# The down product ahead of the next expert's gate and up products, in a mixture-of-experts phase on one core

## The chip, the core and the metric

The kernel runs on one core of one Trainium2 chip. The metric is the device time of one execution in microseconds (us). The kernel before the change has a median of 1230.93 us over three runs (1230.57 to 1232.11).

## The reference, cut to what matters

The whole program is a small language-model tower: token embedding, four attention-like blocks, a small expert layer, a 16-head attention layer, and at the end a layer with 64 experts. The change touches that last layer only. Each of 2048 tokens picks 8 experts; what is computed for the rows of the experts is

```python
xe = jnp.zeros((E, CAP, H), x.dtype).at[sorted_e, pos].set(tok_sorted, mode='drop')
h = jax.nn.silu(jnp.einsum('ech,efh->ecf', xe, w1)) * jnp.einsum('ech,efh->ecf', xe, w3)
ye = jnp.einsum('ecf,ehf->ech', h, w2)
...
out = jax.ops.segment_sum(vals * flat_w[:, None], flat_t, num_segments=T)
```

with E = 64 experts, CAP = 256 rows each, H = 256 and 128 hidden units. The products with w1 and w3 are called gate and up here, the one with w2 is the down product. The last line adds each expert's weighted rows into the rows of their tokens.

## The kernel before, in words

Three phases follow one another: `core_phase` (embedding, blocks, small expert layer), `attention_router_phase` (attention, the shared expert, the routing; it also scatters the tokens' rows into `xe` in HBM, 256 places for each expert), and `experts_phase`. The change lies in `experts_phase`, in the function `body` of TensorE (line 2540).

Only experts that some token chose are worked on. The first 16 (EARLY) have their weights in SBUF before the phase begins, in parts of `left`, `right` and `qn`; later ones are loaded into `x_wt`, a ring of four. All engines run the same steps s = 0, 1, 2, ..., the first 18 written out (`for s in range(EARLY + 2)`), the rest in the loop of `expert_steps`, which goes on by halves of four steps while there are chosen experts left. One step handles three experts at three stages:

- TensorE, `body(s, l)`: four transposes of the rows of expert s into `pX[s % 2]` (L2545, semaphore `s_t`); gate and up products of expert s - 1 into `pU` (L2559, eight matmul passes, `s_u`), after the weights and `s_xt` have come; down product of expert s - 2 into `pY` (L2568, four matmul passes, `s_y`), after the hidden values of that expert (`s_hd`) and after ScalarE has emptied `pY` of the expert two before (`s_ye`).
- ScalarE: copies `pX` to `x_rowsT` (L2582, `s_xt`); sigmoid of the gate product of expert s - 1 (L2586, `s_sg`; the profile calls its output `a_ET`, whose memory it shares); then scales the down product of expert s - 2 into `x_ye` (L2592, two instructions, `s_ye`). This order is written out and the change leaves it as it is.
- VectorE: first `addressed(s, l)`, which waits until the rows of expert s have come and the sums of expert s - 4 have landed (`s_ad`), then copies the places and shares of expert s out of the rows (L2644, L2645, `s_hm`). After that sgg and hid, the two multiplications for expert s - 1 (L2653, L2655), which end with `s_hd`.
- GpSimd (POOL): for expert s - 2, waits for `s_ye` and for the landing of the expert two before (which went to the same target), then issues two indirect DMAs (L2509) that add 128 rows each. Even experts add into `out`, odd ones into `odd`; at the end `odd` is added to `out` by four DMAs (L2522).
- SyncE issues loads: rows of an expert four ahead (L2446, after `s_t` and `s_hm` of the expert whose place they take), and weights (L2452, after `s_y` of the expert whose place they take). They follow one another in one queue.

```python
def body(s, l):                       # ScalarE, L2579
    act.wait_ge(s_t, i0 + s + 1)
    ... rowsT of s                    # L2582
        act.wait_ge(s_u, i0 + e + 1)
        ... sigmoid of s - 1          # L2586
        act.wait_ge(s_y, i0 + e + 1)
        ... ye of s - 2               # L2592
```

Of the kernel before, what the change touches and what calls it, by code (L numbers as in the profile page):

```python
# [13 lines left out]
P = 128  # L14
T = 2048
D = 256
KD = D // P
# [1466 lines left out]
SPE = CAP // P  # L1484
# [3 lines left out]
HID = 128  # L1488
# [840 lines left out]
RINGX = 4  # L2329
# [18 lines left out]
def expert_steps(eng, chosen, body):  # L2348

    with eng.Fori(EARLY // RINGX, NEXP // RINGX) as l:  # L2350
        with eng.If(chosen > RINGX * l):
            for s in range(2, 2 + RINGX // 2):
                body(s, l)
            with eng.If(chosen > RINGX * l + RINGX // 2):
                for s in range(2 + RINGX // 2, 2 + RINGX):
                    body(s, l)
                eng.nop()
            eng.nop()


def experts_phase(nc, ctx0, g, a):
# [3 lines left out]
    with ctx:  # L2365
        def sb(name, shape, dt=F32):
            return ctx.enter_context(nc.sbuf_tensor(name, shape, dt))

        def pb(name, shape, dt=F32):
            return ctx.enter_context(nc.psum_tensor(name, shape, dt))  # L2370

        def sem(name):
            return ctx.enter_context(nc.semaphore(name))
# [22 lines left out]
        hid = sb("x_hid", [P, RINGX, CAP])  # L2396
# [3 lines left out]
        pY = [pb(f"x_pY{i}", [P, SPE, D]) for i in range(2)]  # L2400
# [23 lines left out]
        s_hd = sem("x_hidden_ready")  # L2424
        s_y = sem("x_down_done")
        s_ye = sem("x_ye_ready")
# [3 lines left out]
        def early_one(e, l):  # L2430
            return isinstance(l, int) and e < EARLY

        def weights_of(e, l):
            return ahead[e] if early_one(e, l) else wt[:, e % RINGX, :]

        def load_chosen(eng):
            eng.wait_ge(s_tb, 1)
            return eng.value_load(counts[0:1, 0:1], min_val=EARLY, max_val=NEXP)  # L2438
# [86 lines left out]
        @block.tensor  # L2525
        def _(pe):
            def listed(s):
                if s == 0:
                    pe.matmul(pC[:, 0, :], taken[:, :], ones_b[:, :], start=True, stop=True).then_inc(s_c, 1)
                if s == 2:  # L2530
                    pe.wait_ge(s_cb, 1)
                    pe.matmul(pC[:, 1, :], before[:, :], chosen_b[:, :], start=True, stop=True)
                    pe.matmul(pC[:, 2, :], ones_b[:, :], chosen_b[:, :], start=True, stop=True).then_inc(s_pl, 1)
                if s == 4:
                    pe.wait_ge(s_se, 1)
                    for i in range(2):
                        last = pe.matmul(pL[:, i, :], expert[:, i, :], sel[:, :], start=True, stop=True)
                    last.then_inc(s_lt, 1)

            def body(s, l):  # L2540
                i0 = RINGX * l
                pe.wait_ge(s_rw[s % RINGX], 16 * (l + s // RINGX + 1))
                for i in range(SPE):
                    for k in range(KD):
                        last = pe.transpose(pX[s % 2][:, k * CAP + i * P:k * CAP + (i + 1) * P],  # L2545
                                            rows[:, s % RINGX, i, k * P:(k + 1) * P], ident[:, :])
                last.then_inc(s_t, 1)
                if 1 <= s:
                    e = s - 1
                    weights = weights_of(e, l)  # L2550
                    if early_one(e, l):
                        pe.wait_ge(g["s_ew"][e // RINGX], 16 * RINGX)
                    else:
                        pe.wait_ge(s_wt[e % RINGX], 16 * (l + (e - EARLY) // RINGX + 1))
                    pe.wait_ge(s_xt, i0 + e + 1)
                    for u in range(2):
                        for k in range(KD):
                            o = (u * KD + k) * HID
                            last = pe.matmul(pU[e % 2][:, u, :], weights[:, o:o + HID],  # L2559
                                             rowsT[:, e % RINGX, k * CAP:(k + 1) * CAP], start=(k == 0), stop=(k == KD - 1))  # L2560
                    last.then_inc(s_u, 1)
                if 2 <= s:
                    e = s - 2
                    weights = weights_of(e, l)
                    pe.wait_ge(s_hd, i0 + e + 1)
                    pe.wait_ge(s_ye, i0 + e + 1)
                    for i in range(SPE):
                        last = pe.matmul(pY[e % 2][:, i, :], hid[:, e % RINGX, i * P:(i + 1) * P],  # L2568
                                         weights[:, 2 * KD * HID:], start=True, stop=True)
                    last.then_inc(s_y, 1)  # L2570

            for s in range(EARLY + 2):
                listed(s)
                body(s, 0)
            expert_steps(pe, load_chosen(pe), body)

        @block.scalar
# [197 lines left out]
```

## Time and profile before

| what | value |
|---|---|
| median of three runs | 1230.93 us |
| span of the profiled execution | 1236.4 us |
| the profiled execution's own time | not given beside its span |
| experts' phase, from its first instruction to the end of the span | 1088.4 to 1236.4 us |
| TensorE busy over the span | 89% |
| GpSimd busy over the span | 26% |

The span reaches from the first to the last instruction of the profiled execution and is 5.5 us longer than the median of the unprofiled runs. Of the profiled execution no other time is given. The profile's start times count from the start of the span. A row of the timeline gives start, duration, engine, line, operation, tiles and count, and in brackets the idle time of the engine before it and what ended it. Starts of successive groups on TensorE tell more than its durations, since its matmuls overlap one another.

### The profile page before, as it was taken

How to read it: one execution, taken by the hardware profiler on the slowest of the kernel's cores; microseconds unless marked ns; L12 is line 12 of the kernel's file. 1: busy time of each engine (PE TensorE's matmuls, PEld its weight loads, DVE VectorE, ACT ScalarE, POOL GpSimd, SP SyncE). 2: the span in 40 equal slices, each digit the busy share in tenths (PEclk: the TensorE clock that was granted, in tenths of full speed). 3: DMA queues.
4: the chain of work that ended last, by engine and by line, in shares of the span. 5: the costliest groups of instructions: out<-in, count | busy, mean ns of one | idle time of the engine just before them, and what ended most of it. 6: DMA issues, size and time to landing. Idle time of an engine off the chain costs nothing. (4 is left out here: it accounts for less than half of the span.)

```text
span 1236.4 us, 16294 instructions
## 1 busy us (share of the span) xinstructions
PE 1099.6 (89%) x4826; PEld 719.3 (58%) x4826; DVE 757.8 (61%) x2088; ACT 580.1 (47%) x973; POOL 316.1 (26%) x316
## 2 busy tenths in 40 slices
PE   4899999999999999999999989868988778787882
PEld 3556557656665765676576566635545445476661
DVE  2577665785777578567758763657787765332221
ACT  2572563464356446535644634545656542033341
POOL 6030010011001001100301010332006573557775
PEclk9999999999999999999999989879989778899896
DMA  5300110220022211102430000377522215279897
GB/s 129 117 1 1 48 73 21 82 94 27 21 72 68 68 60 47 59 33 83 151 141 1 18 1 2 79 161 127 105 53 94 71 56 214 62 169 186 170 232 138
DMA packets 58452, 103.05 MB, mean 83 GB/s; under 512 B 10858, under 2 KB 38214, under 8 KB 58123
## 3 DMA queue, kind: packets, MB, share of 16 engines
q1 hardware_dynamic: 39227, 59.29, 17.9%
q0 software_dynamic: 19152, 42.92, 13.5%
q8 instruction: 30, 0.49, 0.2%
q14 instruction: 43, 0.35, 0.1%
HBM read 58.59 MB, written 53.00 MB: 90 GB/s over the span
## 5 line engine op out<-in xcount | busy, mean ns | idle before, releaser
L563 PE MATMUL b_ring<-left 128*128 128x256 f32 x960 | 212.1, 379 | 0.0
L553 PE MATMUL b_ring<-right,left 128*128 128x512 f32 x480 | 208.4, 592 | 0.0
L563 PEld LDWEIGHTS b_ring<-left 128*128 128x128 f32 x960 | 181.4, 190 | 25.0 <-issue 1.0
L1104 POOL TENSOR_TENSOR b_rstd<-b_veps,b_mhalf 128x4 f32<-128x4 f32 x31 | 36.7, 1185 | 560.1 <-DVE b_veps L1178 560.1
L553 PE MATMUL b_ring<-XT,b_wqkv 128*128 128x512 f32 x384 | 170.1, 592 | 0.0
L553 PEld LDWEIGHTS b_ring<-right,left 128*128 128x128 f32 x480 | 91.2, 190 | 114.8 <-issue 103.0
L853 ACT ACTIVATE left<-b_ring,b_cur 128x512 f32<-128x512 f32 x128 | 88.0, 687 | 65.4 <-PE b_ring L553 44.3
L553 PEld LDWEIGHTS b_ring<-XT,b_wqkv 128*128 128x128 f32 x384 | 71.6, 190 | 77.6 <-issue 76.9
L1290 DVE RECIPROCAL b_mixing<-b_mixing 128x1024 f32<-128x1024 f32 x16 | 104.8, 6553 | 0.5
L2085 ACT ACTIVATE a_ET<-a_pB 128x512 f32<-128x512 f32 x128 | 74.2, 595 | 44.5 <-PE a_pB L1835 43.2
L1769 POOL DMA_INDIRECT xe<-m_row,m_idx x84 | 82.7, 984 | 46.2 <-issue 28.2
L2113 DVE TENSOR_REDUCE nmax<-a_pA 128x2 f32<-128x512 f32 x112 | 74.6, 688 | 29.5 <-PE a_pA L1811 28.1
L903 ACT ACTIVATE b_mixing<-b_ring,b_ncur 128x512 f32<-128x512 f32 x64 | 44.0, 688 | 101.6 <-PE b_ring L553 101.6
L850 ACT ACTIVATE b_ffo<-b_ffo 128x512 f32<-128x512 f32 x32 | 20.1, 629 | 120.1 <-DVE b_ffo L1224 120.1
L1257 DVE TENSOR_TENSOR right<-b_ffo,right 128x1024 f32<-128x1024 f32 x16 | 19.6, 1224 | 76.2 <-ACT b_ffo L850 76.2
L1835 PE MATMUL a_pB<-right,left 99*128 99x256 bf16 x256 | 55.9, 306 | 7.6 <-ACTq L2017 4.9
L563 PE MATMUL b_ring<-b_wo,right 128*128 128x256 f32 x256 | 59.7, 387 | 2.9 <-DVE right L1294 2.9
L2644 DVE CAST x_home<-a_ET 128x2 int32<-128x2 f32 x32 | 6.1, 192 | 91.5 <-DMA odd<-x_ye,x_home 55.0
L1811 PE MATMUL a_pA<-right,left 96*128 96x256 bf16 x224 | 48.7, 307 | 11.0 <-DVE nmax L2113 9.6
L563 PEld LDWEIGHTS b_ring<-b_wo,right 128*128 128x128 f32 x256 | 49.7, 195 | 10.3 <-DVE right L1294 3.3
L1224 DVE TENSOR_TENSOR b_ffo<-b_ring,b_rows 128x512 f32<-128x512 f32 x32 | 22.1, 690 | 51.7 <-PE b_ring L563 32.3
L1184 DVE SCALAR_TENSOR_TENSOR right<-right,b_mv,b_rows 128x256 f32<-128x256 f32 x128 | 53.3, 477 | 0.0
(336 smaller groups left out, 1871.3 us busy)
## 6 DMA issues: line engine op xcount, KB each, us to landing
xe<-b_nil POOLq DMA_DIRECT2D x16, 1284.0 KB, 5.9
a_ET<-xe SPq DMA_DIRECT2D x32, 321.0 KB, 4.0
left<-in_w SPq DMA_DIRECT2D x8, 1024.0 KB, 5.4
x_wt<-in_wexp SPq DMA_DIRECT2D x16, 384.0 KB, 4.7
b_wqkv<-in_wqkv SPq DMA_DIRECT2D x4, 768.0 KB, 4.6
b_rows<-in_rows SPq DMA_DIRECT2D x8, 384.0 KB, 5.0
right<-qparts SPq DMA_DIRECT2D x16, 192.0 KB, 4.9
left<-qparts SPq DMA_DIRECT2D x16, 192.0 KB, 5.0
```

The lines of the kernel that those rows point to most:

```text
L553: last = pe.matmul(bank[:, :], lhsT(k), rhs(k), start=(k == 0), stop=(k == n_k - 1))
L563: last = pe.matmul(bank[:, j * D:(j + 1) * D], src[:, k, tile], weights[:, k, :], start=(k == 0), stop=(k == n_k - 1))
L853: act.activation(H[:, f, :], bank[:, :], ACT.Gelu_apprx_tanh, bias=col("b1", f)).then_inc(s_h, 1)
L903: act.activation(nqk[:, j, m, :], bank[:, :], ACT.Relu, scale=-1.0, bias=ncur[:, KD * j + m:KD * j + m + 1])
L1104: pool.tensor_tensor(rstd[:, :], veps[:, :], mhalf[:, :], ALU.pow).then_inc(s_rs, 1)
L1184: last = dve.scalar_tensor_tensor(src[:, j, :], src[:, j, :], mv[:, j, 0:1], gain, ALU.subtract, ALU.mult)
L1290: chain.link(dve.reciprocal(rec, den))
L1769: pool.indirect_dma_start(g["xe"][0:SLOTS, :], bass.IndirectOffsetOnAxis(ap=idx[:, t, k:k + 1].bitcast(U32), axis=0), row[:, t, :], None, ...
L1811: last = pe.matmul(pA[hd % 2][:, nt, :], left[0:ROWS, slot, hd, nt * P:(nt + 1) * P], right[0:ROWS, slot, hd, :], start=True, stop=True)
L1835: last = pe.matmul(pB[hd % 2][:, mt, :], left[0:ROWS + SPLIT, slot, hd, mt * P:(mt + 1) * P], right[0:ROWS + SPLIT, slot, hd, :], start=Tr ...
L2085: act.activation(ET[:, hd % ERING, :, :], pB[hd % 2][:, :, :], ACT.Exp, scale=4.0).then_inc(s_e, 1)
L2113: dve.tensor_reduce(nmax[:, :, hd], pA[hd % 2][:, :, :], AX.X, ALU.max, negate=True).then_inc(s_m, 1)
```

## The change

On TensorE, in each step, the block with the down product of expert s - 2 moves in front of the block with the gate and up products of expert s - 1. The waits move with their blocks. No other engine's program changes.

```diff
@@ -2545,6 +2545,15 @@
                         last = pe.transpose(pX[s % 2][:, k * CAP + i * P:k * CAP + (i + 1) * P],
                                             rows[:, s % RINGX, i, k * P:(k + 1) * P], ident[:, :])
                 last.then_inc(s_t, 1)
+                if 2 <= s:
+                    e = s - 2
+                    weights = weights_of(e, l)
+                    pe.wait_ge(s_hd, i0 + e + 1)
+                    pe.wait_ge(s_ye, i0 + e + 1)
+                    for i in range(SPE):
+                        last = pe.matmul(pY[e % 2][:, i, :], hid[:, e % RINGX, i * P:(i + 1) * P],
+                                         weights[:, 2 * KD * HID:], start=True, stop=True)
+                    last.then_inc(s_y, 1)
                 if 1 <= s:
                     e = s - 1
                     weights = weights_of(e, l)
@@ -2559,15 +2568,6 @@
                             last = pe.matmul(pU[e % 2][:, u, :], weights[:, o:o + HID],
                                              rowsT[:, e % RINGX, k * CAP:(k + 1) * CAP], start=(k == 0), stop=(k == KD - 1))
                     last.then_inc(s_u, 1)
-                if 2 <= s:
-                    e = s - 2
-                    ...
-                    last.then_inc(s_y, 1)
```

## Rows read from the trace of the kernel before

**Rows 1.** Windows view: engines' busy time, clock, DMA share and GB/s by stretch.

```profile
core 0: us, PE busy (x) PEld busy (x) DVE busy (x) ACT busy (x) POOL busy (x), PEclk, DMA share, GB/s
1088.00:1237.00 149.00, 103.96 (x503) 84.48 (x503) 34.92 (x143) 53.18 (x123) 98.99 (x69) 0.90 0.86 179
...
1166.00:1174.00 8.00, 6.21 (x19) 5.10 (x20) 2.07 (x8) 1.59 (x4) 4.99 (x4) 0.57 0.73 146
1174.00:1214.00 40.00, 33.06 (x163) 26.15 (x161) 10.32 (x40) 17.22 (x41) 29.65 (x20) 1.00 1.00 221
```

**Rows 2.** Chain of waits, experts' phase: start, duration, what.

```profile
1135.71 5.26 DMA odd<-x_ye,x_home
...
1159.18 7.40 DMA odd<-x_ye,x_home
...
1198.96 6.21 DMA out<-x_ye,x_home
...
1218.99 3.83 DMA odd<-x_ye,x_home
```

**Rows 3.** Timeline of one late step, all engines.

```profile
1198.56 0.84 ACT L2592 ACTIVATE x_ye<-x_pY,x_share 128x256 f32<-128x256 f32 x2 [1.36 <-PE x_pY L2568]
...
1198.79 1.89 PE L2559 MATMUL x_pU<-x_rowsT,x_wt 128*128 128x256 f32 x8
...
1200.72 0.38 ACT L2586 ACTIVATE a_ET<-x_pU 128x256 f32<-128x256 f32 x1 [0.84 <-PE x_pU L2559]
...
1201.11 0.17 DVE L2644 CAST x_home<-a_ET 128x2 int32<-128x2 f32 x1 [3.78 <-DMA odd<-x_ye,x_home]
...
1201.76 0.42 DVE L2655 TENSOR_TENSOR x_hid<-x_sgg,x_pU 128x256 f32<-128x256 f32 x1
...
1202.23 1.13 PE L2568 MATMUL x_pY<-x_wt,x_hid 128*128 128x256 f32 x4 [1.55 <-DVE x_hid L2655]
...
1203.20 0.60 PE L2545 MATMUL x_pX<-ident,a_ET 128*128 128x128 f32 x4
1203.49 0.84 ACT L2592 ACTIVATE x_ye<-x_pY,x_share 128x256 f32<-128x256 f32 x2 [2.39 <-PE x_pY L2568]
...
1203.71 1.55 POOL L2509 DMA_INDIRECT odd<-x_ye,x_home  x1 [0.31 <-issue]
...
1207.87 1.55 POOL L2509 DMA_INDIRECT out<-x_ye,x_home  x1 [0.30 <-issue]
```

**Rows 4.** Who waited for whom, experts' phase: total us, times, longest.

```profile
PE x_pY L2568 <- DVE x_hid L2655: 21.1, 17, 4.1
...
POOL out L2509 <- ACT x_ye L2592: 6.8, 6, 4.6
...
POOL odd L2509 <- ACT x_ye L2592: 1.1, 1, 1.1
```

**Rows 5.** Timeline of the first steps, where no landing is waited for.

```profile
1092.77 0.42 DVE L2655 TENSOR_TENSOR x_hid<-x_sgg,x_pU 128x256 f32<-128x256 f32 x1
...
1094.54 0.38 ACT L2586 ACTIVATE a_ET<-x_pU 128x256 f32<-128x256 f32 x1 [1.13 <-PE x_pU L2559]
1094.95 0.42 DVE L2653 TENSOR_TENSOR x_sgg<-a_ET,x_pU 128x256 f32<-128x256 f32 x1 [1.16 <-ACT a_ET L2586]
...
1095.40 0.84 ACT L2592 ACTIVATE x_ye<-x_pY,x_share 128x256 f32<-128x256 f32 x2 [0.48 <-PE x_pY L2568]
1095.41 0.42 DVE L2655 TENSOR_TENSOR x_hid<-x_sgg,x_pU 128x256 f32<-128x256 f32 x1
...
1099.09 1.59 POOL L2509 DMA_INDIRECT out<-x_ye,x_home  x1 [0.30 <-issue]
```

**Rows 6.** DMA issues, 1100 to 1156 us, then 1170 to 1208 us: count, median us to landing.

```profile
out<-x_ye,x_home POOLq DMA_INDIRECT x15, 3.9
...
out<-x_ye,x_home POOLq DMA_INDIRECT x10, 5.8
```

**Rows 7.** SyncE's waits, experts' phase.

```profile
SPq L2452 <- PE x_pY L2568: 23.7, 11, 5.7
```

More of the change, by code:

```diff
@@ L2561, in body @@
                     last.then_inc(s_u, 1)
-                if 2 <= s:
-                    e = s - 2
[L2564 to L2569, printed above, removed]
-                    last.then_inc(s_y, 1)
             for s in range(EARLY + 2):
```

## The prediction

> **What bounds the kernel now.** I read the windows first, to see what the stretch around the change looks like; then the chain of waits, to see what sets its pace; then single steps of the timeline, to see how much room there is beside that pace. The experts' phase takes the last 149 us of the span. TensorE is busy for 104 of them, GpSimd for 99, and the DMA engines have a mean share of 0.86, which is 1.00 in the late stretch where weights are loaded too [rows 1]. So none of them is idle, and the share of busy time does not tell which one decides. The chain of waits does: it is a string of DMA landings of the adds, from 3.8 to 7.4 us each [rows 2]. An expert's second add is issued, it lands, and 2.70 us after the landing the second add of the next expert with the same target is out (1198.96 + 6.21 = 1205.17, then 1207.87) [rows 2, 3]. Two such strings, `out` and `odd`, alternate. Over the 29 intervals from the second add of expert 0 at 1099.09 to that of expert 29 at 1218.99 this gives 119.9 / 29 = 4.13 us for each expert [rows 2, 5].
>
> TensorE stands beside this string. In 17 of 30 steps its down product waits for the hidden values, 21.1 us in all [rows 4], and the hidden values wait for a landing: VectorE is released by one at 1201.11 and ends hid at 1201.76 + 0.42 = 1202.18, the down product starts at 1202.23 [rows 3]. While VectorE waits there, the gate and up products of the next expert are already done (start at 1198.79) and their sigmoid too (1200.72). That work ahead is what the change gives up.
>
> **The change part by part.** It adds and removes no instruction. It moves 4 matmul passes ahead of 8, and with them two waits.
>
> 1. The wait for the hidden values now stands ahead of the gate and up products. Queued behind it on TensorE are U(e+1), the gate and up products, and then the transposes; for U(e+1) waits ScalarE's sigmoid, for that VectorE's sgg and hid of expert e+1, and for these the next down product. That closes a loop of one expert: hid to down product 0.05, down product to the next group on TensorE 0.97 (1202.23 to 1203.20), gate and up products to sigmoid 1.93 (1198.79 to 1200.72) [rows 3], sigmoid to sgg 0.41, sgg to hid 0.46, hid 0.42 [rows 5]. Sum 4.24 us. Before, this loop did not exist, since U(e+1) ran while hid of expert e was waited for. It is longer than the 4.13 us at which the experts pass now, so TensorE, ScalarE and VectorE in turn become a bound of their own.
>
> 2. ScalarE's program still has the sigmoid of expert e+1 ahead of ye of expert e. Its ye therefore starts 0.05 + 0.97 + 1.93 + 0.40 = 3.35 us after hid of expert e, the 0.40 being the sigmoid with its gap [rows 3]. Before, it was 1203.49 - 1202.18 = 1.31 [rows 3]. The down product comes earlier in the program and its result leaves 2.04 us later. What room had ye? From the end of ye to the second add takes 2.85 us when nothing else is waited for (1096.24 to 1099.09) [rows 5]. Expert 25 had 1203.71 - 1199.40 = 4.31, so 1.46 us of room; expert 26 had 1207.87 - 1204.33 = 3.54, so 0.69 [rows 3]. The 2.04 us are more than either.
>
> 3. So there is a second loop, over three experts, because VectorE's hid of expert e waits for the landing of expert e - 3 through the places it copies first. Landing to hid's end 0.05 + 1.07 (1201.11 to 1202.18) [rows 3], 3.35 to ye, 0.84 for ye, 2.85 to the second add, then the landing L: 8.16 + L. For L = 4.56 it equals three turns of the first loop (12.72); above that it decides.
>
> 4. The transposes, their copy and the loads. The transposes run after U(e+1), in the time in which TensorE waits for hid, so they cost nothing; without that gap, which is 4.24 - 0.97 - 1.73 or some 1.5 us, they would cost their 0.43. SyncE's weight loads wait for the down product (11 times, 23.7 us) [rows 7]; it comes no later after hid than before, and the weights are wanted four experts later, more than 16 us at either pace. I cost them at nothing.
>
> 5. The clock. Between 1166 and 1174 us the granted clock is 0.57, between 1174 and 1214 it is 1.00 [rows 1]; of the two levels 2.4 and 1.2 GHz, TensorE was on the lower for 0.86 of those 8 us, 6.9 us, after standing still behind hid for up to 4.1 us [rows 4]. TensorE's part of the new loop is 2.90 of 4.24 us and would grow by half in real time there: 6.9 x 2.90 / 4.24 / 2 = 2.4 us, of which the old order hid a part. I take 2.0; the ends are 0 and two such stretches, 4.8. The Trainium skill (TensorE: Matmul & The Clock Gate, A second HAM failure mode) says that frequent short idles between groups of matmuls can make the clock alternate between its levels. The trace has such idles in nearly every late step at 1.00; what the rule would make of it is a rival below.
>
> The sum, in second adds. **Start:** hid of expert 0 ends at 1093.19 [rows 5]; + 3.35 + 0.84 + 2.85 = 1100.23 against 1099.09, +1.1. **Experts 0 to 15:** landings of `out` have a median of 3.9 here [rows 6], one of `odd` took 5.26 [rows 2]; their mean, 4.6, gives about the first loop's 4.24 x 15 = 63.6 against 1159.18 - 1099.09 = 60.1, +3.5. **Experts 15 to 26:** here landings have a median of 5.8 [rows 6]. The adds and loads will be spread a little more, so I take an estimate of 5.4, nearest to that row: (8.16 + 5.4) / 3 = 4.52, x 11 = 49.7 against 48.7, +1.0; a landing of 7.40 like that at 1159.18 [rows 2] adds (7.4 - 5.4) / 3 = 0.7. **Experts 26 to 29:** 12.7 against 11.1, +1.6. **Clock:** +2.0. In all +9.9 us. What follows the last landing does not change.
>
> The sum is made against the profiled execution, whose span of 1236.4 us is 5.5 us above the median of 1230.93; of that execution no other time is shown. I carry the difference over one to one: 1230.9 + 9.9 = 1240.8, rounded to 1241.
>
> **The bounds of the unknown terms.** Low: landings all so short that only the first loop counts, no half clock: 29 x 4.24 - 119.9 + 1.1 = +4.2; if my reading of that loop is long by 0.05 us a turn, +2.7. High: landings of 5.26 in the early part (4.47 x 15 - 60.1 = +7.0), 5.8 in the late one (4.65 x 11 - 48.7 = +2.5), +0.5 for the stall, +1.6, +1.1, +4.8 for the clock: +17.5.
>
> **The rivals.**
>
> *The earlier down product pays.* GpSimd waited for ye 6 times for `out`, 6.8 us, 4.6 of it at the start, and once for `odd`, 1.1 us: 3.3 us without the start [rows 4]. If ye left right behind the down product, up to 3.3 us could go: 1227.6. It decides if ScalarE can take ye ahead of the sigmoid that stands before it in its program; against it stands that program's order. The Trainium skill (PSUM — Partial Sum Buffer, Engine vs sequencer instructions) calls ScalarE's queue strict FIFO; by that this gain can't arise. Chance 3%.
>
> *The landings hide it.* If adds at a wider spacing land in 3.8 us throughout [rows 2] and the first loop is really at 4.13 or less, both kernels run at one pace; with the start alone it is +1.1, 1232.0. For it: the two paces are only 0.11 us apart. Against it: the first 15 experts went at 4.01 and the last three at 3.71, which the new loop can't follow. Chance 6%.
>
> *The clock falls.* If TensorE stays on the lower level through the steps, its 2.90 us become 5.8, a turn 7.14 us, and 29 turns 207 against 120: +87, 1318. It would take idles like those before to bring the clock down; 1174 to 1214 us has them at 1.00 [rows 1]. Chance 3%.
>
> *The forecast,* two loops through three engines: 88%.
>
> **How the numbers follow.** 1241 is the likeliest case. The range 1233.5 to 1248.5 is +2.7 to +17.5 around the median; the clock's fall and the gain lie outside it, as does part of the tails of the forecast. About 0.2% (2.5 us) is what a measurement of this kernel can tell from no change. Faster 0.03; within it the second rival, 0.06; slower the forecast and the fall of the clock, 0.91.
>
> **What would show it.** In the profile after: in nearly every step TensorE waits for hid ahead of the down product, some 1.3 us, and no longer in 17 of 30; U follows the down product; ye starts right after the sigmoid, 3.3 us behind hid; GpSimd waits for ScalarE's ye some 25 times in place of 7; second adds of experts 0 to 15 at 4.2 to 4.3 us, later ones at 4.4 to 4.6; the chain of waits runs through TensorE, ScalarE and VectorE instead of landings alone. The phase before 1088 us is unchanged. Wrong would be: ye ahead of a sigmoid, a pace under 4.2, or adds that still wait for landings alone.

## The result and the profile after

The changed kernel takes 1244.81 us (1242.89 to 1246.72) beside 1231.52 us for the kernel before: the ratio is 1.0087, with a 95% interval of 1.0062 to 1.0111, so it is slower by 7.6 to 13.7 us. The ratio is the one given with the measurement; the two medians, 13.3 us apart, have a quotient of 1.0108, which lies inside the same interval. The profiled execution has a span of 1244.5 us, 8.1 more than that of before. The forecast was 1241, in a range of 1233.5 to 1248.5.

The windows of the changed kernel. The columns are those of [rows 1]:

```profile
core 0: us, PE busy (x) PEld busy (x) DVE busy (x) ACT busy (x) POOL busy (x), PEclk, DMA share, GB/s
1166.00:1174.00 8.00, 5.88 (x30) 4.73 (x29) 1.92 (x8) 3.18 (x8) 6.20 (x4) 1.00 0.93 209
1174.00:1214.00 40.00, 29.65 (x144) 24.28 (x144) 8.77 (x33) 13.51 (x36) 27.52 (x18) 1.00 0.96 218
```

In the 40 us from 1174 TensorE is busy for 29.7, where it was 33.1; GpSimd for 27.5 where it was 29.7; the DMA share is 0.96 where it was 1.00. Everything got less busy at once: each expert takes longer, and no engine or queue is used more than before. The waits tell why.

Who waited for whom in the changed kernel's steps, as in [rows 4]:

```profile
ACT a_ET L2586 <- PE x_pU L2568: 85.3, 31, 3.7
...
PE x_pY L2554 <- DVE x_hid L2655: 31.9, 30, 2.1
POOL out L2509 <- ACT x_ye L2592: 20.5, 15, 5.7
DVE x_sgg L2653 <- ACT a_ET L2586: 13.1, 13, 2.8
...
POOL odd L2509 <- ACT x_ye L2592: 7.8, 8, 1.4
```

The down product now waits for hid in 30 of 30 steps (before in 17). ScalarE waits 85.3 us for the gate and up products. VectorE waits 13 times for the sigmoid, before in 2 steps. GpSimd waits for ye 23 times in place of 7.

The timeline of two steps shows the loop itself, to be read against [rows 3]:

```profile
1142.64 0.83 ACT L2592 ACTIVATE x_ye<-x_pY,x_share 128x256 f32<-128x256 f32 x2
1142.94 0.17 DVE L2644 CAST x_home<-a_ET 128x2 int32<-128x2 f32 x1 [3.53 <-DMA odd<-x_ye,x_home]
...
1143.60 0.42 DVE L2655 TENSOR_TENSOR x_hid<-x_sgg,x_pU 128x256 f32<-128x256 f32 x1
...
1144.08 1.13 PE L2554 MATMUL x_pY<-left,x_hid 128*128 128x256 f32 x4 [1.31 <-DVE x_hid L2655]
...
1145.05 1.89 PE L2568 MATMUL x_pU<-x_rowsT,left 128*128 128x256 f32 x8
...
1146.12 0.17 DVE L2644 CAST x_home<-a_ET 128x2 int32<-128x2 f32 x1 [2.09 <-DMA out<-x_ye,x_home]
...
1146.97 0.38 ACT L2586 ACTIVATE a_ET<-x_pU 128x256 f32<-128x256 f32 x1 [3.01 <-PE x_pU L2568]
1147.25 0.83 ACT L2592 ACTIVATE x_ye<-x_pY,x_share 128x256 f32<-128x256 f32 x2
1147.39 0.42 DVE L2653 TENSOR_TENSOR x_sgg<-a_ET,x_pU 128x256 f32<-128x256 f32 x1 [0.97 <-ACT a_ET L2586]
1147.84 0.42 DVE L2655 TENSOR_TENSOR x_hid<-x_sgg,x_pU 128x256 f32<-128x256 f32 x1
...
1148.32 1.13 PE L2554 MATMUL x_pY<-left,x_hid 128*128 128x256 f32 x4 [0.95 <-DVE x_hid L2655]
...
1150.83 1.57 POOL L2509 DMA_INDIRECT out<-x_ye,x_home  x1 [0.31 <-issue]
```

From one down product to the next it is 1148.32 - 1144.08 = 4.24 us: 0.97 to the gate and up products, 1.92 to the sigmoid, 0.42 to sgg, 0.45 to hid, 0.42 + 0.06 to the next down product. No landing holds up that turn: the one that VectorE waits for has come by 1146.12, before the sigmoid starts. The first hid shown had waited for one (3.53 us behind `odd`). Its ye starts at 1147.25, which is 3.23 us after hid's end at 1144.02; it stands behind the sigmoid.

The chain of waits, which before was landing after landing [rows 2], in the same stretch:

```profile
1137.74 5.12 DMA odd<-x_ye,x_home
1142.94 0.09 DVE x_home L2644
...
1143.60 0.43 DVE x_hid L2655
1144.08 1.13 PE x_pY L2554 x4
1145.21 1.74 PE x_pU L2568 x8
...
1147.25 0.84 ACT x_ye L2592 x2
...
1150.83 1.57 POOL out L2509
```

This is the second loop of the prediction, row by row: landing, hid, down product, gate and up products, ye, add.

### The profile page after: what moved, and what is told of

Its sections match the earlier page's. It is cut to its first block and busy times, and to the rows that moved or that the text cites. A ratio compares the mean times of both kernels' runs of the same rounds, so it can differ in the third digit from the quotient of the medians.

```text
span 1244.5 us, 16294 instructions
## 1 busy us (share of the span) xinstructions
PE 1097.3 (88%) x4826; PEld 717.6 (58%) x4826; DVE 761.0 (61%) x2088; ACT 576.6 (46%) x973; POOL 316.4 (25%) x316
## 3 DMA queue, kind: packets, MB, share of 16 engines
q0 software_dynamic: 19152, 42.92, 13.2%
```

## The experiments

Runs of one and the same kernel spread by some 14 us on the chips used here (the kernel before: 1227.5 to 1241.6 us), and the experts' steps begin at different times in the traces. So two numbers stand beside each time. **Steps** is the time from the start of the first transposes (L2545) to the start of the last add (L2509, `odd`), and **turn** is the time from the first to the last start of hid (L2655) divided by its 30 intervals. Both come from the minimum and maximum start that the view of a line gives:

| kernel | hid starts, first to last | turn | steps |
|---|---|---|---|
| before | 1092.8 to 1216.0 | 4.11 | 130.5 |
| before, second trace | 1089.2 to 1210.8 | 4.05 | 128.8 |
| after | 1092.0 to 1223.6 | 4.39 | 139.6 |
| after, second trace | 1091.8 to 1225.7 | 4.46 | 142.0 |
| after, ye first | 1087.7 to 1214.9 | 4.24 | 133.3 |
| before, ye first | 1091.6 to 1212.7 | 4.04 | 128.2 |
| before, ye first, second trace | 1095.3 to 1216.6 | 4.04 | 128.4 |
| after, transposes between | 1095.7 to 1236.3 | 4.69 | 148.7 |
| after, gate ahead | 1090.0 to 1216.0 | 4.20 | 133.5 |
| after, gate ahead and ye first | 1087.4 to 1207.9 | 4.02 | 127.4 |
| after, half the adds | 1083.8 to 1211.1 | 4.24 | |
| before, half the adds | 1091.3 to 1188.1 | 3.23 | |

**ScalarE's ye ahead of the sigmoid, in the changed kernel.**

```diff
@@ ScalarE, body
-                    act.wait_ge(s_u, i0 + e + 1)
-                    ... sigmoid of expert s - 1
                     act.wait_ge(s_y, i0 + e + 1)
                     ... ye of expert s - 2
+                    act.wait_ge(s_u, i0 + e + 1)
+                    ... sigmoid of expert s - 1
```

> The changed kernel, with ScalarE's ye of expert s - 2 put ahead of the sigmoid of expert s - 1. My theory has two loops: one of 4.24 us for each expert (down product, gate and up products, sigmoid, sgg, hid), and one over three experts through a landing, which holds 2.04 us of ye waiting behind the sigmoid. Only the second gets shorter, to (6.1 + L) / 3 for each expert, so the pace becomes 4.24 throughout: second adds of expert 0 to 29 in about 123 us in place of 128.0, time 1239 to 1241 us. Rival, that the late ye is the whole cost and TensorE's order is free: back to 1231 to 1233 us and a pace of 4.13.

Measured: 1236.06 us beside 1235.31, ratio 1.0014 (0.9990 to 1.0039). All 30 turns are 4.24 us long, and the second adds of expert 0 to 29 take 123.65 us (1093.0 to 1216.7), as the theory of two loops has it. The time missed: 1239 to 1241 us had been reckoned from the first pair of medians, 13.3 us apart, while the traces stood 9 apart, and here the ratio puts what is left at 1.7 us (1.2 less than nothing to 4.8 more). Against the two traces of before, 2.8 to 4.5 us of the steps are left. The ratio alone can't tell that from nothing, and so not from the rival either; it is the turns, 4.24 throughout in place of the rival's 4.13, that speak against the rival.

**The same exchange in the kernel before.**

> The kernel before, with the same exchange on ScalarE alone. My theory: a loop of about 3.5 us for each expert (hid, down product, ye, sigmoid, sgg, hid) appears, under the 4.13 us of the landings, so no change: 1230 to 1233 us. Rival, that any serial loop through the three engines costs, or that ScalarE's order matters by itself: 1235 us or more.

Measured: 1233.1 us beside 1235.31, ratio 0.9994 (0.9964 to 1.0023), turn 4.04. The loop is there: no two starts of hid are less than 3.24 us apart (3.5 was expected), where the kernel before has two that are 1.39 us apart. Under a pace of 4.1 it costs nothing that can be seen.

**The transposes inside the loop.**

```diff
@@ TensorE, body
-                transposes of expert s
                 if 2 <= s:
                     ... down product of expert s - 2
+                transposes of expert s
                 if 1 <= s:
                     ... gate and up products of expert s - 1
```

> The changed kernel, with the transposes moved between the down product and the gate and up products, so that they lie in the loop. They take 0.43 us from their start to that of the next group. My theory: 4.24 + 0.43 = 4.67 us for each expert, 29 turns 135.4 us in place of 128.0, time about 1252 us (1250 to 1254). Rival, that landings set the pace and TensorE's order only moves idle time about: 1243 to 1246 us.

Measured: 1255.61 us beside 1235.31, ratio 1.0175 (1.0128 to 1.0223), turn 4.69. The time is 1.6 us above the range that was expected, and the second adds of expert 0 to 29 take 136.6 us where 135.4 was; the rival's 1243 to 1246 is far off. Two steps of its timeline, TensorE alone:

```profile
1128.91 1.13 PE L2548 MATMUL x_pY<-qn,x_hid 128*128 128x256 f32 x4 [1.38 <-DVE x_hid L2655]
...
1129.88 0.60 PE L2554 MATMUL x_pX<-ident,a_ET 128*128 128x128 f32 x4
...
1130.31 1.89 PE L2568 MATMUL x_pU<-x_rowsT,qn 128*128 128x256 f32 x8
...
1133.59 1.13 PE L2548 MATMUL x_pY<-qn,x_hid 128*128 128x256 f32 x4 [1.38 <-DVE x_hid L2655]
```

A turn is 4.68 us, 0.44 longer, and 0.43 of it are the transposes (1129.88 to 1130.31). They cost nothing where they stood; put into the loop they cost their time in every step, though TensorE still idles for 1.38 us in each. The adding is one for one, so the loop binds.

**The gate product ahead of the down product, the up product behind it.**

```diff
@@ TensorE, body
+                    ... gate product of expert s - 1 (4 of 8 passes)
                     ... down product of expert s - 2
-                    ... gate and up products of expert s - 1
+                    ... up product of expert s - 1 (4 of 8 passes)
                     last.then_inc(s_u, 1)
```

> The changed kernel, with the gate product (four of the eight passes) put back ahead of the down product and the up product left behind it. My theory: the loop loses 0.87 us and is 3.37, under 4.13; the loop through a landing is 7.3 + L over three experts, 4.2 with L = 5.4 and less with shorter ones. So nearly all of the loss goes: 1231 to 1235 us. Rival, that it is the down product ahead of any gate or up product that costs (half of the loss for half of the passes): about 1238 us.

Measured: 1238.57 us beside 1235.31, ratio 1.0053 (1.0021 to 1.0085), steps 133.5. My expectation missed and the time is the rival's. The loss that stays is 6.5 us by the ratio (2.6 to 10.5), 3.3 by the medians, and 3.0 to 4.7 by the steps against the two traces of before. The first loop did get shorter, to the 3.37 that were reckoned: where no landing intervenes, the next hid follows after 3.38 us (1131.94 to 1135.32 in its timeline). Yet that part of the loss stayed. The starts of ye gave the next question: worked out from its timeline, ye starts 2.42 us after hid's end on the mean of 30 steps, where it was 1.81 before and 3.23 in the changed kernel.

**Half of the adds, after and before.** Only the first of each expert's two adds is issued; the sums of the other 128 rows are left out.

```diff
@@ GpSimd, body
-                    for i in range(SPE):
+                    for i in range(1):
                         pool.indirect_dma_start(
...
-                            compute_op=ALU.add).then_inc(s_ad[e % 2], 16)
+                            compute_op=ALU.add).then_inc(s_ad[e % 2], 32)
```

> The changed kernel with only the first of the two adds of each expert (the sums of the other 128 rows are left out), so that a landing string and GpSimd bind far less. My theory: hid of successive experts stays exactly one turn of 4.24 us apart, 28 turns 118.7 us from expert 1 to 29, since that loop holds no add; the last hid about 4 us earlier than with all adds. Rival, that landings set the pace of the changed kernel: 3.0 to 3.5 us for each expert.

> The kernel before with the same adds left out. My theory: without the serial loop the experts follow at TensorE's own pace of 3.03 us a step in the early part, and between that and 3.7 us where weights are loaded; some 20 to 28 us less from hid of expert 1 to hid of expert 29 than the changed kernel with the same adds left out. Rival, that both kernels are then equal because something common binds: a difference under 5 us.

Measured, after: VectorE's timeline of two steps:

```profile
1138.50 0.42 DVE L2653 TENSOR_TENSOR x_sgg<-a_ET,x_pU 128x256 f32<-128x256 f32 x1 [2.30 <-ACT a_ET L2586]
1138.95 0.42 DVE L2655 TENSOR_TENSOR x_hid<-x_sgg,x_pU 128x256 f32<-128x256 f32 x1
1140.53 0.17 DVE L2644 CAST x_home<-a_ET 128x2 int32<-128x2 f32 x1 [1.15 <-DMA odd<-x_ye,x_home]
...
1142.74 0.42 DVE L2653 TENSOR_TENSOR x_sgg<-a_ET,x_pU 128x256 f32<-128x256 f32 x1 [1.62 <-ACT a_ET L2586]
1143.19 0.42 DVE L2655 TENSOR_TENSOR x_hid<-x_sgg,x_pU 128x256 f32<-128x256 f32 x1
```

hid follows hid after 4.24 us, here and over all 28 turns from expert 1 to 29 (118.8 us), although the landings come early: VectorE has copied the places by 1141 and then waits for the sigmoid. With the same adds left out, the kernel before needs 92.7 us for these turns, 26.1 less, inside the 20 to 28 that were expected. Its down product waits only 6 times for hid:

```profile
PE x_pY L2568 <- DVE x_hid L2655: 2.6, 6, 0.9
```

From hid of expert 1 to 29 the missing adds save the kernel before 24.4 us (117.1 to 92.7) and the changed one 4.3 (123.1 to 118.8), which is what its second loop had cost it; below 4.24 us a turn it can't go. The times are 1231.5 and 1209.1 us, one run each; they are 22.4 apart, where with all adds it was some 11. This settles that the new order made a bound of its own, and excludes that landings alone set the changed kernel's pace.

**The changed kernel once more.**

> The changed kernel once more, beside runs of the kernel before on this chip, since single runs of the kernel before spread over 14 us there. My theory: from the first transposes to the second add of expert 29 it is 139.6 us in the one trace and 130.5 in the other, so a ratio of 1.0074, between 1.005 and 1.010. Rival, that the 13 us between the first medians are the change's whole effect: 1.010 or more.

Measured: 1244.34 us beside 1234.39, ratio 1.0094 (1.0069 to 1.0120), steps 142.0. The ratio lies inside the 1.005 to 1.010 that were expected, but nearer to the rival's 1.010 than to 1.0074, and its interval holds both: this run does not decide between them. With the first interval it puts the loss at some 8 to 15 us, most likely 11. This second trace is 2.3 us longer than the first over the steps. Its longest two turns follow one another:

```profile
1139.81 0.17 DVE L2644 CAST x_home<-a_ET 128x2 int32<-128x2 f32 x1 [4.22 <-DMA out<-x_ye,x_home]
...
1140.47 0.42 DVE L2655 TENSOR_TENSOR x_hid<-x_sgg,x_pU 128x256 f32<-128x256 f32 x1
...
1140.94 1.70 PE L2554 MATMUL x_pY<-qn,x_hid 128*128 128x256 f32 x4 [2.01 <-DVE x_hid L2655]
...
1142.44 3.05 PE L2568 MATMUL x_pU<-x_rowsT,left 128*128 128x256 f32 x8
...
1146.40 0.42 DVE L2655 TENSOR_TENSOR x_hid<-x_sgg,x_pU 128x256 f32<-128x256 f32 x1
```

and the windows view has, in the columns of [rows 1],

```profile
1140.00:1148.00 8.00, 6.11 (x21) 4.91 (x22) 2.36 (x9) 1.74 (x5) 3.57 (x3) 0.79 0.72 132
```

A late landing holds hid back to 1140.47. After it the granted clock is on the lower of its two levels for 0.42 of these 8 us (1.0 less 0.79, over 0.5), 3.4 us: the eight passes take 3.05 us in place of 1.89, and the next hid follows after 5.93 us in place of 4.24. So 1.7 us of the 2.3 are one turn at the lower clock, the rest late landings.

**ye first in the kernel before, once more.**

> The kernel before with ScalarE's ye ahead of the sigmoid, once more and in more rounds: its trace was 2.3 us shorter over the steps (128.25 against 130.5 us), its ratio 0.9994 with an interval of 0.9964 to 1.0023. Theory: a gain of some 2 us, ratio 0.997 to 0.999, from ye leaving 1.3 us after hid in every step. Rival: no difference, 1.000, and the 2.3 us are one execution's landings.

Measured: 1231.94 beside 1234.39 us, ratio 0.9974 (0.9947 to 1.0000). This touches 1 at its end.

**Gate ahead and ye first.** The edits of the gate experiment and of the first one together.

> The changed kernel with the gate product ahead of the down product, the up product behind it, and ScalarE's ye ahead of the sigmoid. With the gate product ahead alone 3.0 us of the change's loss stayed over the steps (133.5 against 130.5 us), which my sum did not hold. Theory: that rest is ye, which left 2.42 us after hid in place of 1.3, behind the sigmoid; with ye first the steps take 128 to 130 us and the ratio is 0.997 to 1.001. Rival: the rest is the order on TensorE and stays, 133 us or more, ratio 1.003 to 1.006.

Measured: 1231.61 beside 1232.54 us, ratio 0.9987 (0.9961 to 1.0012), steps 127.4, even below the 128 to 130 that were expected. The rest of the loss in the gate experiment was ScalarE's order: TensorE's is the same in both, and with ye right behind the down product nothing of the loss remains.

**The kernel before once more.**

> The kernel before once more, for a second trace. Theory: the steps repeat within 1.5 us (129 to 132 us from the first transposes to the second add of expert 29), so that the differences of 9 to 11 us of the changed kernel and of 2.2 us of the one with ye first stand. Rival: the landings make the steps of the kernel before vary by 3 us or more from execution to execution, and the 2.2 us are nothing.

Measured: steps 128.8 against 130.5 us, so they repeat within 1.8 us, a little more than the 1.5 that was expected. The changed kernel's 9 to 13 us stand. The 2.2 us by which ye first was shorter shrink to 0.5 against this trace; with intervals that hold 1, whether it beats the kernel before stays open.

## Why the prediction was right, and where it was not

*The first loop.* Right, to 0.01 us: 4.24 worked out of rows of before, 4.24 between down products after. It holds 28 turns out of 28 as soon as nothing else binds (half the adds, ye first).

*The second loop.* Right in its course: in the first trace 10 of the 30 turns are longer than 4.24 us, by 4.4 us together, each time because a place was copied late; ye starts 3.23 us after hid where 3.35 was put, since the two instructions of ScalarE overlap a little (1146.97 and 1147.25 are 0.28 apart, 0.40 was put). That ye would start 2.04 us later than before was read from a single step of before, with 1.31; over 30 steps it was 1.81 there on the mean, so it moved by 1.42. The sum used only the 3.35 and does not suffer. The run with ye first takes this loop away and with it 128.0 - 123.7 = 4.3 us between the second adds of expert 0 and 29 (1099.3 to 1227.3 after), a little over half of what the change had cost there (128.0 - 119.9 = 8.1). The first loop holds the other 3.8. Against the second traces of the two kernels (130.3 and 118.1 us) the shares are 6.7 and 5.5, so the split is known to some 2 us.

*The terms, in second adds.* Start: +1.1 forecast; the second add of expert 0 came 11.6 us after the first transposes in place of 10.6, so +1.0. Experts 0 to 15: 63.6 forecast, 64.3 measured (67.2 in the second trace). Experts 15 to 26: 49.7, and 0.7 for a long landing, forecast; 49.3 and 49.6 measured. Experts 26 to 29: 12.7 forecast, 14.5 and 13.6 measured. That term was mis-sized: I let only the first loop count there, but hid of expert 28 still waits for the landing of expert 25, from the stretch with loads. The row for it in the profile after is

```profile
1214.42 0.17 DVE L2644 CAST x_home<-a_ET 128x2 int32<-128x2 f32 x1 [4.04 <-DMA odd<-x_ye,x_home]
```

and the down products around it are 1215.55 - 1210.43 = 5.12 us apart in place of 4.24.

*The clock.* +2.0 was put on every execution, and the first trace has none of it: the granted clock is 1.00 in its windows from 1088 to 1214 us, where before it was 0.57 for 8 us [rows 1]. The second trace of the changed kernel has one stretch of 3.4 us, which cost 1.7. Its size was off by its own figures, too: with a turn of 7.14 us at the lower clock, as the third rival has it, 6.9 us of it lose 6.9 x (1 - 4.24 / 7.14) = 2.8 us and not 2.4. In the first trace TensorE's longest wait for hid was 4.1 us before and is 2.1 after. Without this term the forecast would have been +7.9; that the sum came out near the first trace is luck, since this miss made up for the last term, which was too small. The rule of the Trainium skill (TensorE: Matmul & The Clock Gate, A second HAM failure mode), that frequent short idles can make the clock alternate, hardly shows here: TensorE idles in all 30 steps of both traces, for 1.1 us on the mean, and the clock is at 1.00 throughout in the first and fell once in the second, after a wait of 2.0 us.

*The sum.* +9.9 forecast; over the steps the traces give 9.1 for the first pair and 13.2 for the second, the two ratios 10.7 and 11.6, the first two medians 13.3. The sum was made against a longer execution of the kernel before than its median: a traced execution is 1.6 to 1.7 us longer in time than in span (1246.22 beside 1244.5), so the one with a span of 1236.4 took an estimated 1238.1 us, 7 above the median, and its second trace has a span of 1231.0 and is 1.8 us shorter over the steps.

*The rivals.* The earlier down product pays: no; ye stayed behind the sigmoid as ScalarE's program has it. Even with ye first the changed kernel gains nothing over the kernel before. The landings hide it: no; the run with half the adds shows the loop where landings bind least. The clock falls: not through the steps; once, for 3.4 us, in one of the two traces.

*What I said the profile would show.* 1.3 us of waiting for hid in nearly every step: 1.1 in all 30. Some 25 waits of GpSimd for ye: 23. Turns of 4.4 to 4.6 in the late part: 49.3 / 11 = 4.48.

## What to carry to other kernels

An in-order engine that serves two stages of a pipeline should reach its wait for the younger result with the independent work already issued; taking the older item first looks like an earlier result, but puts the wait ahead of work that others need, and closes a loop through all of them. Add up that loop from rows of the trace before and compare it with the present pace: here 0.1 to 0.2 us more in each of 30 turns was 4 to 6 us of the loss, and the sign could be told though the size hung on other waits. Then follow the moved result into the next engine's program order, since here ScalarE held it behind exactly the work that had been pushed back.

## What was not expected of the hardware

TensorE met the lower clock in the steps for a few us at a time, in some executions of either kernel. The kernel before has two such stretches in its first trace, the one of [rows 1] and an earlier one:

```profile
1118.00:1122.00 4.00, 4.00 (x14) 3.28 (x14) 1.04 (x4) 1.43 (x3) 3.39 (x3) 0.57 0.92 217
```

What TensorE did there:

```profile
1117.74 1.32 PE L2568 MATMUL x_pY<-right,x_hid 128*128 128x256 f32 x4 [2.63 <-DVE x_hid L2655]
...
1167.79 2.07 PE L2568 MATMUL x_pY<-x_wt,x_hid 128*128 128x256 f32 x4 [4.07 <-DVE x_hid L2655]
```

In its second trace two stretches stand at waits of 3.16 and 2.30 us (down products at 1114.58 and 1130.94), and in the second of the changed kernel one at a wait of 2.01. With ye first in the kernel before, one stands at a wait of 1.90 (1198.21). So one of the longer waits for hid, from 1.9 to 4.1 us, stands at each of these drops. But waits of 2.33 us (before, second trace, 1163.09) and 2.05 us (after, 1179.64) had none, so its length alone does not decide, and what else does stays open.

The landings can't be compared between the first two traces: the views give a landing for the adds into `out` only before (median 4.3 us, and 5.8 in the late part [rows 6]) and into `odd` only after (4.7, and 5.6). The second trace of the kernel before has both: 4.3 us for `out` and 5.3 for `odd`, and 5.4 for `odd` in the late part. Beside these, `odd` after takes 4.7 and 5.0 us over all experts and 5.6 and 5.7 in the late part of its two traces. A steady effect of the evenly spread adds is not shown.
